# CIN recommender on one core: a Gram in four row tiles, one accumulator bank, ten looked-up fields

### What does this kernel compute?

```python
# B = 2048, F = 39 fields, D = 16; 14 of the tables have 1000 rows
e = stack([tbl_f[ids[:, f]] for f in range(39)], axis=1)       # (B, 39, 16)
x, outs = e, []
for W in (W0, W1):                                             # 128 x 39*39, 128 x 128*39
    inter = (x[:, :, None, :] * e[:, None, :, :]).reshape(B, -1, 16)
    x = einsum('bid,hi->bhd', inter, W)
    outs.append(x.sum(axis=-1))                                # out0, out1
h = concatenate(outs + [dense_ctx], axis=1)                    # (B, 272)
h = maximum(h @ W_top1 + b_top1, 0)                            # 512
h = maximum(h @ W_top2 + b_top2, 0)                            # 256
y = h @ W_top3
```

### Which lines change?

The Gram of a block is multiplied in four row tiles of 32 partitions instead of two of 64. Each row tile has a bank of `mid` of its own, and `diag` holds two scaled copies of the fields instead of four, so each matmul has 80 columns instead of 160. The two accumulator banks become one: out1 of both tiles of a pair, both halves of the first dense layer, the second and the third share it. Their places in the periods are set anew, and `o0` and `z1` lie in the buffers of `h1`. Ten fields are looked up instead of eight. VectorE makes the next product behind a period's other small work instead of ahead of it. The batch's order of rows follows the new tiling.

```diff
 J = F + 1
-LOOK, SMALLS = 8, 14
+LOOK, SMALLS = 10, 14
 TABLES = [f"tbl_{f}" for f in range(F)]
...
 PH = PB // HB
-FULL = GROUPS - 1
-QB = GB // 2
+RT = 4
+QB = GB // RT
...
-OUT1 = {(6, 0): (0, 0, 6), (6, 1): (0, 6, 13), (7, 0): (0, 13, 19), (7, 1): (0, 19, 26), (8, 0): (0, 26, 32), (8, 1): (0, 32, F),
-        (9, 0): (1, 0, 6), (9, 1): (1, 6, 13), (10, 0): (1, 13, 19), (10, 1): (1, 19, 26), (11, 0): (1, 26, 32), (11, 1): (1, 32, F)}
-OUT0_AT, Z1_AT = (5, 9), (8, 11)
-L1_AT, L2_AT, L3_AT = 12, 14, 15
+OUT1 = {(7, 1): (0, 0, 10), (8, 0): (0, 10, 20), (8, 1): (0, 20, 29), (9, 0): (0, 29, F),
+        (9, 1): (1, 0, 7), (10, 0): (1, 7, 15), (10, 1): (1, 15, 23), (11, 0): (1, 23, 31), (11, 1): (1, 31, F)}
+OUT0_AT, Z1_AT = (7, 9), 11
+L1_AT, L2_AT, L3_AT = ((12, 1), (13, 1)), (14, 1), (15, 0)
 DENSE_AT = 9
...
         dense = sb("dense", [KD, ROWS2])
-        o0h = sb("o0h", [P, PAIR, TB], F32R)
-        o0l = sb("o0l", [P, PAIR, TB], F32R)
-        z1h = sb("z1h", [P, PAIR, TB], F32R)
-        z1l = sb("z1l", [P, PAIR, TB], F32R)
         h1h = sb("h1h", [P, N1 // P, ROWS2], F32R)
...
+        o0h, o0l = (h1h[:, m, :].rearrange("p (n b) -> p n b", b=TB) for m in (2, 3))
+        z1h, z1l = (h1l[:, m, :].rearrange("p (n b) -> p n b", b=TB) for m in (2, 3))
         h2 = sb("h2", [P, N2 // P, ROWS2])
...
         px = ps("px", [P, COLS])
-        acc = [ps(f"acc{n}", [P, COLS]) for n in range(2)]
-        mid = ps("mid", [P, 3, COLS])
+        acc = ps("acc", [P, COLS])
+        mid = ps("mid", [P, RT, COLS])
...
                     high(it, nxt, 1)
-                for n, at in enumerate(Z1_AT):
-                    mlp, s = of_pair(it, p, at + 1)
-                    if mlp:
-                        wait(act, out1_done, count(it, PAIR, PAIR * s + n + 1))
-                        copy(z1h[:, n, :], acc[n][:, 0:TB]).then_inc(z1_hi, 1)
+                mlp, s = of_pair(it, p, Z1_AT + 1)
+                if mlp:
+                    wait(act, out1_done, count(it, PAIR, PAIR * (s + 1)))
+                    copy(z1h, acc[:, 0:ROWS2].rearrange("p (n b) -> p n b", b=TB)).then_inc(z1_hi, 1)
+                mlp, s = of_pair(it, p, L2_AT[0] + 1)
+                if mlp:
+                    wait(act, l2_done, count(it, 1, s + 1))
+                    wait(act, stored, count(it, 16, 16 * s))
+                    for m in range(N2 // P):
+                        op = act.activation(h2[:, m, :], acc[:, m * ROWS2:(m + 1) * ROWS2], ACT.Relu, bias=bt2[:, m:m + 1])
+                    op.then_inc(h2_ready, 1)
                 if more:
...
                         m = 2 * half + a
-                        at = acc[half][:, a * ROWS2:(a + 1) * ROWS2]
+                        at = acc[:, a * ROWS2:(a + 1) * ROWS2]
                         act.activation(h1h[:, m, :], at, ACT.Relu, bias=bt1[:, m:m + 1])
...
-                mlp, s = of_pair(it, p, L1_AT + 1)
-                if mlp:
-                    first_relu(s, 1)
                 if there or done:
...
                     op.then_inc(diag_ready, 1)
+                for half, (at, _) in enumerate(L1_AT):
+                    mlp, s = of_pair(it, p, at + 1)
+                    if mlp:
+                        first_relu(s, half)
                 if more:
...
                     high(it, nxt, 5)
-                mlp, s = of_pair(it, p, L1_AT)
+                mlp, s = of_pair(it, p, L3_AT[0])
                 if mlp:
-                    first_relu(s, 0)
+                    wait(act, l3_done, count(it, 1, s + 1))
+                    copy(y[:, :], acc[0:1, 0:ROWS2]).then_inc(y_ready, 1)
                 if done:
...
                     b0 = (kx % BLOCKS) * BB
-                    n = FULL * QB
-                    src = mid[:, 0:2, 0:n * J].rearrange("p a (b j) -> p j a b", j=J)
-                    dst = gram[:, (kx // BLOCKS) % 2, :, b0:b0 + 2 * n].rearrange("p j (a b) -> p j a b", a=2)
-                    copy(dst, src)
-                    src = mid[:, 2, 0:2 * QB * J].rearrange("p (b j) -> p j b", j=J)
-                    copy(gram[:, (kx // BLOCKS) % 2, :, b0 + 2 * n:b0 + BB], src).then_inc(gram_kept, 1)
-                mlp, s = of_pair(it, p, L2_AT)
-                if mlp:
-                    wait(act, l2_done, count(it, 1, s + 1))
-                    wait(act, stored, count(it, 16, 16 * s))
-                    for m in range(N2 // P):
-                        op = act.activation(h2[:, m, :], acc[1][:, m * ROWS2:(m + 1) * ROWS2], ACT.Relu, bias=bt2[:, m:m + 1])
-                    op.then_inc(h2_ready, 1)
-                mlp, s = of_pair(it, p, L3_AT)
-                if mlp:
-                    wait(act, l3_done, count(it, 1, s + 1))
-                    copy(y[:, :], acc[1][0:1, 0:ROWS2]).then_inc(y_ready, 1)
+                    src = mid[:, :, 0:GROUPS * QB * J].rearrange("p a (b j) -> p j a b", j=J)
+                    dst = gram[:, (kx // BLOCKS) % 2, :, b0:b0 + BB].rearrange("p j (a b) -> p j a b", a=RT)
+                    copy(dst, src).then_inc(gram_kept, 1)
                 for n, at in enumerate(OUT0_AT):
...
                         t = PAIR * s + n
-                        wait(act, l1_done, count(it, 2, 2 * s))
+                        wait(act, l2_done, count(it, 1, s))
                         wait(act, gram_kept, count(it, PB, BLOCKS * (t + 1)))
...
                 keep_looked(0, 1, g)
-            multiply(0, 0, 0)
-            multiply(0, 0, 1)
-            def make(it, k, c, more):
-                low(it, k, c)
-                if c + 2 < CH:
-                    multiply(it, k, c + 2)
+            for c in range(RING):
+                multiply(0, 0, c)
+            def follow(it, k, c, more):
+                if c + RING < CH:
+                    multiply(it, k, c + RING)
                 elif more:
-                    multiply(it, k + 1, c + 2 - CH)
+                    multiply(it, k + 1, c + RING - CH)
             for c in range(CH):
+                low(0, 0, c)
                 if c == 4:
                     square_low(0, 0)
-                make(0, 0, c, True)
+                follow(0, 0, c, True)
...
                     if more:
+                        low(it, k, c)
                         if c == 4:
                             square_low(it, k)
-                        make(it, k, c, after)
                     for (at, place), chunk in COMPARE_AT.items():
...
                         dve.tensor_tensor(denseT[low_rows, :], dense[low_rows, :], denseT[low_rows, :].bitcast(F32), ALU.subtract).then_inc(dense_lo, 1)
-                    for n, at in enumerate(Z1_AT):
+                    mlp, s = of_pair(it, p, Z1_AT + 1)
+                    if mlp and c == 1:
+                        wait(dve, z1_hi, count(it, 1, s + 1))
+                        dve.tensor_tensor(z1l, acc[:, 0:ROWS2].rearrange("p (n b) -> p n b", b=TB), z1h.bitcast(F32),
+                                          ALU.subtract).then_inc(z1_lo, 1)
+                    for half, (at, _) in enumerate(L1_AT):
                         mlp, s = of_pair(it, p, at + 1)
-                        if mlp and c == 1:
-                            wait(dve, z1_hi, count(it, PAIR, PAIR * s + n + 1))
-                            dve.tensor_tensor(z1l[:, n, :], acc[n][:, 0:TB], z1h[:, n, :].bitcast(F32),
-                                              ALU.subtract).then_inc(z1_lo, 1)
-                    for half in range(2):
-                        mlp, s = of_pair(it, p, L1_AT + 1)
-                        if mlp and c == (2, 5)[half]:
+                        if mlp and c == 2:
                             wait(dve, h1_hi, count(it, 2, 2 * s + half + 1))
                             m = slice(2 * half, 2 * half + 2)
-                            dve.tensor_tensor(h1l[:, m, :], acc[half][:, :].rearrange("p (m b) -> p m b", b=ROWS2),
+                            dve.tensor_tensor(h1l[:, m, :], acc[:, :].rearrange("p (m b) -> p m b", b=ROWS2),
                                               h1h[:, m, :].bitcast(F32), ALU.subtract).then_inc(h1_lo, 1)
...
                                               ALU.subtract).then_inc(out0_lo, 1)
+                    if more:
+                        follow(it, k, c, after)
                     if isinstance(it, int) and it == 0 and c == CH - 1:
...
-                    places = [[(g, 0, g) for g in range(FULL)] + [(FULL, 2, 0)],
-                              [(FULL, 2, 1)] + [(g, 1, g) for g in range(FULL)]]
-                    for n in range(GROUPS):
-                        for a in range(2):
-                            g, bank, at = places[a][n]
-                            rows = slice(P // 2 * a, P // 2 * a + P // 2)
-                            if (a, bank) == (0, 2):
-                                wait(pe, third_bank, count(it, PB, j + 1))
-                            op = pe.matmul(mid[:, bank, at * QB * J:(at + 1) * QB * J], xT[rows, g, :],
+                    for g in range(GROUPS):
+                        for a in range(RT):
```

(49 more changed lines are left out.)

### Where does the old version spend its time?

One profiled execution on the slowest core, in us unless ns is written; L12 is line 12 of the kernel. 1 busy time (PEld: TensorE's weight loads), 2 busy tenths in 40 slices (PEclk: granted clock), 3 DMA queues, 4 the chain that ended last, 5 costly groups with the idle time before them and its releaser, 6 DMA issues.

```text
span 803.5 us, 16758 instructions
## 1 busy us (share of the span) xinstructions
PE 691.7 (86%) x5568; PEld 586.9 (73%) x5568; DVE 638.0 (79%) x1061; ACT 540.7 (67%) x1163; POOL 516.4 (64%) x488
## 2 busy tenths in 40 slices
PE   1305856999899998999899998999899999999897
PEld 1304645888788886888688887888688878888786
DVE  4619779798978999698978899798978897888800
ACT  3014756776867787577867786777767786788742
POOL 6777777777777777777777777777777781000000
PEclk9999978999999999999999999999999999999999
DMA  7289979577859787596959696687949695864000
GB/s 179 47 135 242 168 206 134 127 136 175 131 135 161 161 157 161 117 146 140 141 126 152 148 169 150 144 146 154 146 115 156 136 154 118 156 142 132 1 5 1
DMA packets 209048, 109.46 MB, mean 136 GB/s; under 512 B 175596, under 2 KB 185001, under 8 KB 208886
## 3 DMA queue, kind: packets, MB, share of 16 engines
q1 hardware_dynamic: 193170, 104.52, 62.8%
q0 software_dynamic: 15488, 4.00, 7.3%
q10 hardware_dynamic: 356, 0.52, 0.3%
HBM read 99.00 MB, written 9.97 MB: 136 GB/s over the span
## 4 chain that ended last, share of the span: by engine, by line
PE 49%; POOL 15%; DVE 14%; issue 11%; ACT 5%; DMA 3%; SPq 1%; DVEq 0%; ACTq 0%; POOLq 0%
POOL emb L418 15%; PE acc L786 11%; DVE lo L607 7%; PE px L739 7%; PE px L740 6%; PE mid L767 6%; PE px L741 6%; PE acc L803 3%; DVE onehot L575 3%; PE acc L814 3%; ACT hi L432 2%; DVE ring L602 2%; PE mid L749 2%; PE px L734 2%; PE mid L754 1%
## 5 line engine op out<-in xcount | busy, mean ns | idle before, releaser
L418 POOL DMA_INDIRECT emb<-in_tbl,idx x484 | 516.2, 1067 | 150.2 <-issue 146.1
L432 ACT ACTIVATE hi<-ring 128x512 fp32r<-128x512 f32 x384 | 232.0, 605 | 144.7 <-DVE ring L602 79.7
L607 DVE TENSOR_TENSOR lo<-ring,hi 128x512 fp32r<-128x512 f32 x384 | 262.4, 683 | 64.1 <-ACT hi L432 63.2
L602 DVE TENSOR_TENSOR ring<-ops 128x512 f32<-128x512 f32 x384 | 269.2, 701 | 43.8 <-DMA ops<-eT 25.9
L739 PE MATMUL px<-hi,w0h 128*128 128x512 f32 x384 | 164.2, 428 | 2.3 <-DVE lo L607 2.3
L786 PE MATMUL acc<-gram,w1T 128*128 128x128 f32 x1248 | 158.4, 278 | 0.0
L786 PEld LDWEIGHTS acc<-gram,w1T 128*128 128x128 f32 x1248 | 149.5, 191 | 11.2 <-issue 7.7
L740 PE MATMUL px<-hi,w0l 128*128 128x512 f32 x384 | 157.0, 409 | 0.0
L741 PE MATMUL px<-lo,w0h 128*128 128x512 f32 x384 | 155.4, 405 | 0.0
L432 ACT ACTIVATE gram<-mid 128x960 f32<-128x960 f32 (+1 forms) x128 | 83.4, 711 | 43.0 <-PE mid L767 43.0
L767 PE MATMUL mid<-diag,xT 64*128 64x160 f32 x1024 | 88.1, 311 | 26.2 <-ACT diag L505 20.7
(11 more groups left out here) (67 smaller groups left out, 604.8 us busy)
## 6 DMA issues: line engine op xcount, KB each, us to landing
ops<-eT SPq DMA_DIRECT2D x465, 156.0 KB
emb<-in_tbl,idx POOLq DMA_INDIRECT x484, 5.8
ops<-eT SPq DMA_DIRECT2D x155, 44.0 KB
eT<-emb SPq DMA_DIRECT2D x14, 312.0 KB
eT<-emb SPq DMA_DIRECT2D x14, 296.0 KB
idb<-in_idsT SPq DMA_DIRECT2D x16, 256.0 KB
w1T<-in_W1T SPq DMA_DIRECT2D x1, 2496.0 KB
ops<-eT SPq DMA_DIRECT2D x24, 78.0 KB
```

The costliest lines, as they stand in the source:

```text
L418: pool.indirect_dma_start(out=emb[:, n, f, :], out_offset=None, in_=tables[f], in_offset=bass.IndirectOffsetOnAxis(ap=idx[:, n, f:f + 1], ...
L432: return act.activation(dst, src, ACT.Copy)
L602: dve.tensor_tensor(ring[c % RING][:, :], ops[:, b, n, columns(k)], ops[:, b, m, columns(k)], ALU.mult).then_inc(product, 1)
L607: dve.tensor_tensor(lo[:, c, :], ring[c % RING][:, :], hi[:, c, :].bitcast(F32), ALU.subtract).then_inc(lo_ready, 1)
```

### How long did it take before?

| what | value |
|---|---|
| median of three | 806.45 us |
| profiled execution | 805.3 us, its span 803.5 us |
| TensorE matmul busy | 691.7 us (86%) |
| VectorE busy | 638.0 us (79%) |
| ScalarE busy | 540.7 us (67%) |
| GpSimd busy | 516.4 us (64%) |
| chain that ended last | PE 49%, POOL 15%, DVE 14%, issue 11%, ACT 5% |

### What was predicted before the run?

VectorE and TensorE were taken to share the steady limit. A gain of about 1 us per pair, 7 us over seven pairs, up to 5 us saved at the start and 5 us lost at the end gave 799 us, range 782 to 815.

### What happened to the run time?

The changed kernel takes 875.75 us in the median of four runs (874.41 to 887.5), beside 806.84 us in the median of four for the kernel before. The medians divide to 1.085; the ratio estimated from all runs is 1.090, 95% interval 1.080 to 1.099. The profiled span grows from 803.5 to 874.9 us.

What follows compares the result with a forecast made beforehand.

Steps and rivals of the forecast that it cites:

- the first: Steady part: VectorE and TensorE share the limit, busy 76.91 and 84.14 of 88 us; a pair takes 88.7 us.
- the wait on VectorE: Second dense layer ahead of the Gram: VectorE waits 4.37 us for ScalarE; moving it saves about 4 us per pair.
- VectorE as the tighter engine: Steady part afterwards: VectorE is tighter; sixteen wider compares add 1.9 us per pair, the longer field reduction 0.3.
- the gathers: Start: gathers set the pace, 30 in 40 us; four fewer before tile 4 save up to 5 us.
- the other terms: Gram at 0.8 us, one-bank waits of 1.3 us each, out1 in fewer blocks, 5 us lost at the end.
- a gain of 1 us: Per pair of tiles: what remains of the savings after 3 us is taken back; 7 us over seven pairs.
- estimated 0.8: Gram: 32 passes of half the columns, four side by side, 0.8 instead of 1.36 us; TensorE wins 4 us per pair.
- VectorE's waits for the relus of the one bank: First dense layer's low part: both halves wait for ScalarE in their own blocks, 1.3 us each, ahead of the next product.
- out1 packed into fewer periods: Steady part: up to 19 out1 steps in one block instead of 13 lengthen that block and the lookup block on TensorE.
- a loss of 5 us: End: 16 more out1 steps remain, 32 passes taking 3.7 us, and the dense halves alternate with ScalarE.
- The named way to a slower end: Gram's 32 weight loads hold its passes, one-bank waits stop VectorE 3 us in two blocks: about 820 us; slower 0.26.

### Why was the prediction wrong?

The forecast was 799 us with a range of 782 to 815; the kernel took 875.75 us.

**The main cause was not in the sum: at each of the five jumps back of TensorE's loop its code is loaded again, which costs 51 of the 69 us.** (The loop has six passes of one pair of tiles each.) The step that failed is the first, that a pair of tiles is bound by the work of VectorE and TensorE alone; the loading of code stood at nothing. The four-tile Gram splits each fp32 matmul into two of half the columns, which adds 256 instructions to the loop body; with the two more lookups (64) and a wait it has 1,772 instead of 1,451, and it begins behind 1,711 instructions instead of 1,487. TensorE then stood still with no engine to wait for, up to 6.3 us at the first matmul of a pair and up to 4.8 us a few matmuls later. Behind most of these pauses it ran at the lower clock level of 1.2 GHz (granted 0.50 in the 3.4 us behind one of them), 0.43 instead of 0.23 us between matmuls. On the two sides of one jump a period took 16.1 and 16.7 us; with the reload gone, 10.6 and 10.9. The queue that carries code moved 66 packets of 16.4 KB instead of 17. With TensorE's program written out without a loop the same work took 822.67 us. With the loop unchanged and 32 idle instructions ahead of it, so that it lies differently in the blocks of code, it took 824.67 us with 21 packets. With 96 such instructions it took 835.18 to 850.07 us, with 48 packets in the slowest of four runs. So with one and the same loop body its place decides. The length alone does not: the kernel before, lengthened to 1,771 instructions but beginning behind 1,487, reloaded nothing. Whether the length matters at all beside the place is not shown, because no two runs differ in the length alone with the one reloaded and the other not. Why one place is reloaded and another is not stays open.

Of TensorE's code the Trainium skill, "Runtime: NRT & Kernel Launch", section "Instruction fetch mechanics", says that it is refilled in blocks of 16 KiB, that TensorE's memory holds 2,048 instructions, and that a taken branch to code outside the current window of two blocks stalls until the code is fetched. The size of the block and the stall agree with the traces: 16.4 KB per packet, 5.83 us at one jump. The window of two blocks does not: the jump back over the 1,451 instructions of the kernel before loaded nothing (17 packets in all). How many instructions TensorE's memory holds no run here shows.

**The rest is 18 us. There the wait on VectorE, VectorE as the tighter engine and the gathers failed; the other terms had the right direction.** With the reload gone by the 32 instructions, a pair takes 89.4 us (344.54 to 433.93) against 88.7 before, where I had forecast a gain of 1 us:

- I took away 4 us per pair for the second dense layer put behind the Gram, from a wait of 4.37 us on VectorE. That period shrank only from 15.85 to 13.54 us, and the 26 out1 passes that left it had taken 2.8 us. The wait was not the price: in the kernel before TensorE went without a pause through the second dense layer, the Gram and out1 and began the next block at once, so it, not the waiting VectorE, set the length. The same place of the next pair, 88.7 us on, shows it:

```profile
502.35 1.83 PE L786 MATMUL acc<-gram,w1T 128*128 128x128 f32 x14
503.93 0.48 PE L734 MATMUL px<-sq,wsq 117*128 117x512 f32 x1
```

- The Gram takes 1.13 us instead of 1.36, where I had estimated 0.8. It is still worth its place: with the old Gram in the changed kernel, and no reload, the time was 840.56 us, against 822.67 to 824.67 with the new one and no reload.
- VectorE's waits for the relus of the one bank were estimated at 1.3 us each; with the 32 instructions the trace has 14.3 us in 12 between 200 and 750 us, so 1.2.
- VectorE was expected to become the tighter engine. With the 32 instructions TensorE was busy for 81.14 of 88 us and VectorE for 75.50.
- out1 packed into fewer periods was forecast to lengthen them. The first period of a pair went from 9.77 to 10.9 us and the next from 9.84 to 10.4. The period that took over half of the first dense layer went from 10.04 to 11.56, the one that gave it up from 10.62 to 10.01.

At the start, four gathers fewer were to save up to 5 us. Instead the first block began 5 to 7 us later with ten fields (70.7 to 72.5 us, 68.8 in one run) than in the kernel before (65.5); with eight fields in the changed kernel it began at 67.9. The gathers did not lead there: the queue that writes the first tile's fields waits behind loads of the index rows, which wait for the compares (30.5 us instead of 27.2 in the first 60 us), and began to write at 41.60 instead of 37.48 us. At the end I forecast a loss of 5 us and it was 7 to 9: out1's last run of passes takes 13.22 instead of 10.54 us. With one bank the second dense half waits for the first to pass through ScalarE and VectorE, one more stage with 2.35 us of idle TensorE ahead of it. Behind these pauses TensorE ran most of its second dense layer at the lower clock level of 1.2 GHz (granted 0.50 from 867.3 to 870.3 us), where the kernel before was granted 1.00.

The named way to a slower end, 820 us by weight loads of the small Gram passes and waits on the bank, came near the time without reloads, but by luck and not for its reasons: the Gram gained, and the waits were as small as estimated.

### What carries over to other kernels?

When a change adds instructions to a hardware loop that runs for hundreds of microseconds, look at the packets of the queue that carries code, before and after. The length of the loop body alone is no guide: here a body of 1,771 instructions stayed and one of 1,708 was reloaded. A packet count that rises by several per jump, with waits for "issue" at the first instruction behind the jump, pointed to code being loaded; writing the loop out, or moving it by a few idle instructions, tested that here in one run without touching the work. And before a wait is booked as a gain, see whether the engine that ends the period was idle at all during it.

### What did the runs show of the hardware that was not expected?

- A loop body of 1,772 TensorE instructions was loaded again at each jump at one place in the program, at three of five jumps at a second (in the one run that was profiled), and at none at a third. A reload is nine packets of 16.4 KB (66 less 21, over five jumps) and cost about 10 us per jump (51 us over five).
- With eight looked-up fields a body of 1,708 instructions was reloaded as often (65 packets), yet that kernel took 846.85 us, 29 us less than with ten. The periods beside the jumps account for 22 of them (26 us above the same periods elsewhere, against 49). The number of packets does not give the time.
- 320 TensorE instructions that wait for semaphores long reached lengthened a pair by 32.4 us, 0.10 us each, and TensorE multiplied nothing in that time.
- Written out, 13,872 instructions streamed through, and no block's first matmul waited for issue.
